# The low parts of the gate's weights made at the end of the first tile, unsplit gate products there, and a new vector order in every tile

## The chip, the cores and the metric

One core of one Trainium2 chip runs the program. The metric is the device time of the program in microseconds (us), the median of the runs shown. The engines have short names in the profile: PE is the matrix engine (PEld its loading of stationary operands), DVE the vector engine, ACT the scalar engine, POOL the GpSimd engine, SP the engine that issues most DMAs.

## The reference

`x` is (2, 4096, 512) in float32. Cut to what matters:

```python
xn = layernorm(x)
h = layernorm(xn) * gamma + beta
k, v, q = h @ Wk.T + bk, h @ Wv.T + bv, h @ Wq.T + bq     # 64, 512, 64 wide
W = 0                                                      # (512, 64) for each batch
for t in range(4096):                                      # a scan over time
    y[t] = W @ q[t]
    W = W - 0.01 * outer(W @ k[t] - v[t], k[t])
s = xn + y
xp = xn shifted by one time step (a zero row first)
xr, xk = mu_r * xn + (1 - mu_r) * xp, mu_k * xn + (1 - mu_k) * xp
gate = sigmoid(xr @ W_r.T)
f = gate * (square(relu(xk @ W_k.T)) @ W_v.T)
out = x + s * silu(f)
```

## The kernel before

The two batches are interleaved: 32 tiles (numbered 0 to 31) of 256 time steps each, even ones from one batch and odd ones from the other. Within a tile the scan is solved by chunks of 128 steps: a triangular system is inverted by six doubling levels, and a state (`s_ps`) is carried from one tile of a batch to the next one.

**Split products.** Each large product works on a pair of float32r operands, a high part (rounded, made by ACT) and a low part (the rest, made by DVE or POOL), with three matmuls for one product (`split_mm`: low by high, high by high, high by low). Weights are loaded once by DMA into buffers that are idle then (`WEIGHTS` names them): `W_r` into `gate_r` and `o`, `W_fv` into the two halves of `x_res`. ACT makes the high parts (`weight_high`), DVE and POOL the low ones (`weight_low`). In the first tile POOL makes both low halves of `W_r` (L462) between its first and second `v_low`, and then one half of `W_fv`; DVE makes the other half of `W_fv`.

**The order of the work** is written out by hand, once for each engine. Each engine has a `step(t)` that does tile t together with what is left of the tile before (`p`) and what the next one needs (`n`). The engines are held together by semaphores alone. The first tile has an order of its own on PE and ACT (`first_step`), and on DVE the argument `begun` picks other branches of `step`; the last tile (31) has its own order on every engine. Tiles 1 to 30 use the common `step`.

**Names that the change and the prediction touch.** On DVE: `masked` and `masked_rest` (L998 to L1023) make the masked blocks of the triangular system; `pick_factors(t, i)` (L1029) splits the running inverse for doubling level i and lets PE go on with `couple_blocks(t, i)` (a_ps, L1261); PE's result, copied by ACT (`turned_blocks`), feeds `double_blocks` on PE (x_ps, L1436), which releases the next `pick_factors`. `gate_mix` (L924, tile act) adds the shifted part to `xr`, `gate_low` (L840, tile xrT_lo) makes its low part, `normalise` (L899) makes `xn` of the next tile, `stats` (L884, L891) its mean and variance, `first_column` (L914) the carried column, `key_mix` and `key_low` the same for `xk`. `s_low`, `y_added` and `xn_rebuilt` belong to the tile before. `gated_mix` (L1069, tile g) multiplies gate and product. On ACT: `gate_part` starts `xr` in `act32`, `gate_high` makes its high part, `relu` (L664) overwrites `act32` with the relu of the k products, `squared` squares it, `tanh_r` makes the gate, `transposed` copies the transposed rows out of PSUM into `xt`. On POOL: `norm_scalars` (L398 to L411), `act_low` (L442), `xn_low` (L415), `output` (L448, L450), `keep_scalars` (L423). On PE: `r_part` (wr, xrT) makes the gate's products, `kv_half` (wfv, actT) the last ones, `k_half` (wfk, xkT) the ones before, `kq` (wkq, xnT) the first of a tile.

In the common step DVE runs `masked_rest(t)`, `gate_low(t, 0)`, `gate_low(t, 1)`, `first_column(n)`, `pick_factors(t, 2)`, `s_low(p, 0)`, `y_added(p, 0)`, `pick_factors(t, 3)`, and `relu(t, m)` waits for both `gate_low`s of its tile. `load_x_res` of the first two tiles waits for the low parts of `W_fv`, since `x_res` holds that weight until then.

## Time and profile before

| what | value |
|---|---|
| median of 3 runs | 1169.44 us (1168.8 to 1169.82) |
| the profiled execution's own time | 1168.62 us |
| its span in the profile | 1166.8 us |
| PE busy | 1145.1 us (98%) |
| PE weight load busy | 1000.5 us (86%) |
| DVE busy | 980.1 us (84%) |
| ACT busy | 662.4 us (57%) |
| POOL busy | 574.8 us (49%) |

The profile shows one execution. The span runs from its first to its last instruction; the execution's own time is 1.82 us longer. "Idle before" in square brackets is how long the engine sat idle ahead of an instruction, and what ended it. A row of PEld is the loading of a matmul's stationary operand, which overlaps the matmul before.

### The profile page before, as it was taken

The page shows a single profiled execution, that of the slowest core. Times are in us where ns is not written, and L with a number is a line of the kernel's source. Part 1 is how long each engine was busy: PE and PEld are TensorE (multiplying, and loading weights), DVE is VectorE, ACT ScalarE, POOL GpSimd, SP SyncE. Part 2 cuts the span into 40 slices and gives each one's busy share as a digit, 9 for nine tenths or more (in the row PEclk, how much of TensorE's full clock was granted, in tenths as well). Part 3 has the DMA queues.
Part 4 walks back from the last instruction along what each step waited for, and adds up shares of the span by engine and source line. Part 5 has one row for each costly group of instructions (what it writes and reads, how often), then busy time and mean ns, then how long its engine had stood idle before and what let it go on. Part 6 is the DMA issues. An engine that isn't in the chain of part 4 may idle for free.

```text
span 1166.8 us, 21404 instructions
## 1 busy us (share of the span) xinstructions
PE 1145.1 (98%) x6777; PEld 1000.5 (86%) x6777; DVE 980.1 (84%) x2117; ACT 662.4 (57%) x1466; POOL 574.8 (49%) x629
## 2 busy tenths in 40 slices
PE   7799999999999999999999999999999999999998
PEld 6688888888888888888888888888888888888886
DVE  8788888888888888888888888888888888888885
ACT  7555556555566555555555665555655555555553
POOL 2644455545555444555454555445564445554534
PEclk9899999999999999999999999999999999999999
DMA  5111110111101111101111101111011111011000
GB/s 201 37 46 55 46 53 22 45 54 45 54 20 52 45 54 45 54 18 54 45 54 45 45 27 45 54 45 54 18 54 45 54 45 54 18 54 45 32 31 37
DMA packets 29797, 55.39 MB, mean 47 GB/s; under 512 B 2384, under 2 KB 3024, under 8 KB 29776
## 3 DMA queue, kind: packets, MB, share of 16 engines
q1 hardware_dynamic: 28800, 54.53, 12.9%
q10 hardware_dynamic: 976, 0.60, 0.2%
q8 instruction: 10, 0.16, 0.1%
q14 instruction: 11, 0.09, 0.0%
HBM read 38.35 MB, written 16.78 MB: 47 GB/s over the span
## 4 chain that ended last, share of the span: by engine, by line
PE 77%; DVE 20%; issue 3%; ACT 0%; POOL 0%; POOLq 0%; DVEq 0%
PE f_ps L1261 55%; PE y_ps L1261 6%; PE a_ps L1261 5%; DVE z L1023 5%; DVE xrT_lo L840 4%; PE s_ps L1497 3%; PE x_ps L1436 3%; DVE qg L840 2%; PE f_ps L1295 1%; DVE ypick L1029 1%; DVE ypick L998 1%; DVE ypick L1011 1%; PE b_ps L1405 1%; PE a_ps L1405 1%; DVE kq L1000 1%
## 5 line engine op out<-in xcount | busy, mean ns | idle before, releaser
L427 POOL TENSOR_TENSOR v_lo<-v,v_hi 128x512 fp32r<-128x512 f32 x64 | 83.0, 1297 | 327.3 <-ACT v_hi L536 327.3
L1261 PE MATMUL f_ps<-xkT_hi,wfk_lo 128*128 128x256 f32 x512 | 150.0, 293 | 0.5 <-DVE v L981 0.5
L1029 DVE TENSOR_TENSOR ypick<-x_ps,pick 128x256 f32<-128x256 f32 x160 | 67.9, 425 | 92.3 <-PE x_ps L1436 89.5
L1261 PE MATMUL f_ps<-xkT_hi,wfk_hi 128*128 128x256 f32 x512 | 144.6, 282 | 0.0
L1261 PE MATMUL f_ps<-xkT_lo,wfk_hi 128*128 128x256 f32 x512 | 144.6, 282 | 0.0
L448 POOL TENSOR_TENSOR o<-o,g 128x512 f32<-128x512 f32 x62 | 86.0, 1387 | 104.9 <-DVE o L1082 104.9
L924 DVE SCALAR_TENSOR_TENSOR mix<-xt,rest_mu,mix 128x256 f32<-128x256 f32 x128 | 118.4, 947 | 7.3 <-ACT mix L536 7.3
L536 ACT ACTIVATE turn<-a_ps 128x128 f32<-128x128 f32 x192 | 55.4, 289 | 105.9 <-PE a_ps L1261 104.9
L1261 PE MATMUL f_ps<-wr_hi,xrT_lo 128*128 128x512 f32 x256 | 112.2, 438 | 0.0
L1261 PE MATMUL f_ps<-wfv_hi,actT_lo 128*128 128x512 f32 x256 | 108.3, 423 | 0.1
L1261 PE MATMUL f_ps<-wv_hi,xnT_lo 128*128 128x512 f32 x256 | 107.6, 420 | 0.0
L415 POOL TENSOR_TENSOR xnT_lo<-xt,xnT_hi 128x1024 fp32r<-128x1024 f32 x31 | 68.3, 2204 | 78.7 <-ACT xnT_hi L536 78.7
L442 POOL TENSOR_TENSOR actT_lo<-act,actT_hi 128x512 fp32r<-128x512 f32 x64 | 89.5, 1399 | 34.8 <-ACT actT_hi L672 34.4
L1261 PE MATMUL f_ps<-wr_lo,xrT_hi 128*128 128x512 f32 x256 | 101.1, 395 | 0.0
L1261 PE MATMUL f_ps<-wfv_lo,actT_hi 128*128 128x512 f32 x256 | 100.7, 393 | 0.0
L1261 PE MATMUL f_ps<-wv_lo,xnT_hi 128*128 128x512 f32 x256 | 100.6, 393 | 0.0
L1261 PE MATMUL f_ps<-wv_hi,xnT_hi 128*128 128x512 f32 x256 | 100.3, 392 | 0.0
L1261 PE MATMUL f_ps<-wfv_hi,actT_hi 128*128 128x512 f32 x256 | 99.9, 390 | 0.0
L1261 PE MATMUL f_ps<-wr_hi,xrT_hi 128*128 128x512 f32 x256 | 99.8, 390 | 0.0
L1261 PEld LDWEIGHTS f_ps<-xkT_hi,wfk_lo 128*128 128x128 f32 x512 | 97.7, 191 | 0.7 <-DVE v L981 0.7
L1261 PEld LDWEIGHTS f_ps<-xkT_hi,wfk_hi 128*128 128x128 f32 x512 | 97.9, 191 | 0.0
L1261 PEld LDWEIGHTS f_ps<-xkT_lo,wfk_hi 128*128 128x128 f32 x512 | 97.6, 191 | 0.0
(210 smaller groups left out, 3491.3 us busy)
## 6 DMA issues: line engine op xcount, KB each, us to landing
x_in<-x SPq DMA_DIRECT2D x32, 512.0 KB, 3.3
x_res<-x SPq DMA_DIRECT2D x32, 512.0 KB, 4.2
out<-o SPq DMA_DIRECT2D x64, 256.0 KB, 2.0
stage<-Wv_t SPq DMA_DIRECT2D x2, 512.0 KB, 7.5
g<-Wfk_t SPq DMA_DIRECT2D x2, 512.0 KB, 10.8
x_res<-Wfv_t SPq DMA_DIRECT2D x2, 512.0 KB, 13.6
gate_r<-Wr_t SPq DMA_DIRECT2D x1, 512.0 KB, 11.5
o<-Wr_t SPq DMA_DIRECT2D x1, 512.0 KB, 12.4
```

The costliest lines, as they stand in the source:

```text
L415: nc.gpsimd.tensor_tensor(xnT[1], xt[:, :, 1:TT + 1], xnT[0].bitcast(F32), ALU.subtract).then_inc(xnT_lo, 1)
L427: nc.gpsimd.tensor_tensor(v[t.par][1][:, j], v32, v[t.par][0][:, j].bitcast(F32), ALU.subtract).then_inc(v_lo, 1)
L442: nc.gpsimd.tensor_tensor(actT[1][:, half], act32[:, half], actT[0][:, half].bitcast(F32), ALU.subtract).then_inc(act_lo, 1)
L448: nc.gpsimd.tensor_tensor(o[:, j], o[:, j], g[:, p.par, j], ALU.mult).then_inc(gated, 1)
L536: return nc.scalar.activation(out_, in_, ACT.Copy, **kw)
L840: return V.tensor_tensor(out_, in_, hi.bitcast(F32), ALU.subtract)
L924: last = V.scalar_tensor_tensor(own[:, c], xt[:, c, 0:TT], rest_mu[:, mu, c:c + 1], own[:, c], ALU.mult, ALU.add)
L1023: V.tensor_tensor(z[:, 2:LEVELS + 1], z_sum.unsqueeze(1).to_broadcast([P, LEVELS - 1, C]), couple[:, 2:LEVELS + 1], ALU.mult).then_inc(z_c ...
L1029: V.tensor_tensor(ypick, x_ps[:, 0:C].unsqueeze(1).to_broadcast([P, 2, C]), pick[:, i - 1], ALU.mult).then_inc(picked, 1)
L1261: return nc.tensor.matmul(out_, lhsT, rhs, start=start, stop=stop)
L1436: nc.tensor.matmul(x_ps[:, 0:C], lastT, ox, start=False, stop=False, skip_group_check=True).then_inc(x_up, 1)
L1497: return nc.tensor.matmul(s_ps[p.par], lhsT, rhs, start=False, stop=False, skip_group_check=True)
```

## The change

The low parts of `W_r` are no longer made between the first tile's `v_low`s but at the end of POOL's first step. So that the first tile can do without them, its gate products are made from the unsplit float32 weights and the unsplit float32 rows (`raw`), by one float32 matmul where there were three float32r ones. `W_r` therefore waits in `x_res` and `W_fv` in `gate_r` and `o`; the squares of the first tile go to `g[:, 1]`, because `act32` must hold `xr` until the products are done. The first tile has no `gate_high` and no `gate_low` any more. In the first tile DVE runs `pick_factors(t, 2)` right after the statistics, and `normalise(n)` between the two `gate_mix`es. In the common step `gate_low(t, 1)` and `first_column(n)` move behind `y_added(p, 0)`, so that `pick_factors(t, 2)` follows `gate_low(t, 0)` at once; `relu(t, m)` waits for `gate_low(t, m)` alone.

```diff
-                   (wr, (gate_r, o)), (wfv, (x_res[:, 0], x_res[:, 1]))]
+                   (wr, (x_res[:, 0], x_res[:, 1])), (wfv, (gate_r, o))]
+        def raw(t):
+            return isinstance(t.pair, int) and t.off == 0
+        def squares(t):
+            return g[:, 1].rearrange("p j (c q) -> p (j c) q", q=TT) if raw(t) else act32
# SP, load_x_res
-                    sp.wait_ge((w_lo_pool, w_lo_dve)[t.off], (3, 7)[t.off])
+                    sp.wait_ge(w_lo_pool, (2, 3)[t.off])
+                    sp.wait_ge(r_mm, J)
# POOL, step
                 if main:
                     v_low(t, 0)
-                if first:
-                    pool.wait_ge(z_cut, 1)
-                    weight_low(3, 0)
-                    weight_low(3, 1)
                 if main:
                     v_low(t, 1)
                     at_low(t)
...
                 if nxt:
                     xn_low(n)
+                if first:
+                    weight_low(3, 0)
+                    weight_low(3, 1)
# ACT, relu, tanh_r, first_step
-                act.wait_ge(xr_lo, t.nth(2, 2))
+                if not raw(t):
+                    act.wait_ge(xr_lo, (t + -1).nth(2, m + 1))
+                if raw(t) and j == 0:
+                    act.wait_ge(w_lo_pool, 1)
-                gate_high(t, 0)
-                gate_high(t, 1)
# DVE, step
                 if begun:
                     masked_rest(t)
                     stats(n)
+                    pick_factors(t, 2)
                     gate_mix(t, 0)
+                    normalise(n)
                     gate_mix(t, 1)
-                    pick_factors(t, 2)
                 if prev:
                     qg_low(p)
                 if main and not begun:
                     masked_rest(t)
-                if main:
+                if main and not begun:
                     gate_low(t, 0)
+                    pick_factors(t, 2)
+                if prev:
+                    s_low(p, 0)
+                    y_added(p, 0)
+                if main and not begun:
                     gate_low(t, 1)
-                if begun:
-                    normalise(n)
                 if nxt:
                     first_column(n)
-                if main and not begun:
-                    pick_factors(t, 2)
-                if prev:
-                    s_low(p, 0)
-                    y_added(p, 0)
                 if main:
                     pick_factors(t, 3)
# PE, r_part and kv_half
-                        pe.wait_ge(xr_lo, t.nth(2, 2))
-                        if t.off == 0:
-                            pe.wait_ge(w_lo_pool, 2)
+                        if raw(t):
+                            pe.wait_ge(xr_mix, t.nth(2, 2))
+                            for h in range(2):
+                                pe.wait_ge(w_ld[3][h], 16)
+                        else:
+                            pe.wait_ge(xr_lo, (t + -1).nth(2, 2))
+                            if isinstance(t.pair, int) and t.off == 1:
+                                pe.wait_ge(w_lo_pool, 3)
+                    if raw(t):
+                        last = mm(f, act32[:, c, rows], WEIGHTS[3][1][c // HC][:, c % HC], c == 0, c == CC - 1)
+                    else:
+                        last = split_mm(f, cut(xrT, ALL, c, rows), cut(wr, ALL, c), c == 0, c == CC - 1)
-                        pe.wait_ge(w_lo_pool, 3)
+                        pe.wait_ge(w_lo_pool, 1)
```

## Rows read from the trace of the kernel before

**Rows 1.** Loading queue of PE, timeline: start, duration, instruction, idle before and releaser
```profile
38.47 0.50 PEld L1261 LDWEIGHTS a_ps<-ypick,z 128*128 128x128 f32 x2 [5.49 <-DVE ypick L1029]
74.83 0.30 PEld L1261 LDWEIGHTS a_ps<-ypick,z 128*128 128x128 f32 x2 [0.23 <-DVE ypick L1029]
...
1103.01 0.30 PEld L1261 LDWEIGHTS a_ps<-ypick,z 128*128 128x128 f32 x2 [0.27 <-DVE ypick L1029]
```

**Rows 2.** PE, timeline around level 2 of a common tile
```profile
145.26 0.28 PE L1261 MATMUL f_ps<-xkT_hi,wfk_hi 128*128 128x256 f32 x1
145.38 0.28 PE L1261 MATMUL f_ps<-xkT_lo,wfk_hi 128*128 128x256 f32 x1
145.73 0.49 PE L1261 MATMUL a_ps<-ypick,z 128*128 128x128 f32 x2
```

**Rows 3.** DVE, timeline of the same stretch
```profile
143.31 1.82 DVE L840 TENSOR_TENSOR xrT_lo<-act,xrT_hi 128x512 fp32r<-128x512 f32 x2
...
145.25 0.42 DVE L1029 TENSOR_TENSOR ypick<-x_ps,pick 128x256 f32<-128x256 f32 x1
...
148.34 0.42 DVE L1029 TENSOR_TENSOR ypick<-x_ps,pick 128x256 f32<-128x256 f32 x1 [1.15 <-PE x_ps L1436]
```

**Rows 4.** POOL, timeline of the same stretch
```profile
142.67 1.32 POOL L433 TENSOR_TENSOR ak<-kq,ak 128x256 fp32r<-128x256 f32 x1
```

**Rows 5.** PE, timeline of the first tile and the start of the next
```profile
18.46 3.59 PE L1261 MATMUL y_ps<-stage,z 128*128 128x512 f32 x8
...
38.47 0.80 PE L1261 MATMUL a_ps<-ypick,z 128*128 128x128 f32 x2 [5.28 <-DVE ypick L1029]
...
56.44 0.28 PE L1261 MATMUL f_ps<-xnT_hi,wkq_lo 128*128 128x256 f32 x1
...
60.07 0.33 PE L1443 MATMUL b_ps<-ident,ypick 128*128 128x128 f32 x1 [0.20 <-DVE ypick L1037]
```

**Rows 6.** DVE, timeline of the first tile
```profile
32.08 6.00 DVE L924 SCALAR_TENSOR_TENSOR act<-xt,rest_mu,act 128x256 f32<-128x256 f32 x4
...
39.86 0.99 DVE L899 TENSOR_SCALAR xn<-x_in,mv,st 128x512 f32<-128x512 f32 x2
...
43.18 2.17 DVE L840 TENSOR_TENSOR wfv_lo<-x_res,wfv_hi 128x1024 fp32r<-128x1024 f32 x1
...
53.56 0.69 DVE L1069 SCALAR_TENSOR_TENSOR g<-gate_r,f_ps 128x512 f32<-128x512 f32 x1
...
55.30 0.88 DVE L924 SCALAR_TENSOR_TENSOR act<-xt,rest_mu,act 128x256 f32<-128x256 f32 x2 [0.44 <-ACT act L536]
...
58.04 1.28 DVE L884 BATCH_NORM_STATS2 bn<-x_in 128x6 f32<-128x512 f32 x2
...
59.62 0.39 DVE L1037 TENSOR_TENSOR ypick<-x_ps,pick 128x256 f32<-128x256 f32 x1
```

**Rows 7.** POOL, timeline of the first tile
```profile
36.90 0.90 POOL L433 TENSOR_TENSOR ak<-kq,ak 128x256 fp32r<-128x256 f32 x1
...
38.22 0.69 POOL L400 TENSOR_TENSOR st<-st_tmp,small 128x2 f32<-128x2 f32 x1
...
41.91 2.37 POOL L462 TENSOR_TENSOR wfv_lo<-x_res,wfv_hi 128x1024 fp32r<-128x1024 f32 x1
...
48.30 2.20 POOL L415 TENSOR_TENSOR xnT_lo<-xt,xnT_hi 128x1024 fp32r<-128x1024 f32 x1 [0.53 <-ACT xnT_hi L536]
```

**Rows 8.** ACT, timeline of the first tile
```profile
42.06 0.60 ACT L536 ACTIVATE xt<-f_ps 128x512 f32<-128x512 f32 x1 [0.77 <-PE f_ps L1295]
...
45.58 1.69 ACT L536 ACTIVATE mix<-xt,cols 128x256 f32<-128x256 f32 x4
...
48.13 0.26 ACT L536 ACTIVATE turn<-a_ps 128x128 f32<-128x128 f32 x1
```

**Rows 9.** Busy time by stretch: each engine's us and count, granted clock, DMA share, GB/s
```profile
10.00:14.00 4.00, 2.72 (x21) 2.21 (x19) 3.80 (x10) 3.53 (x6) 2.46 (x3) 1.00 1.01 385
...
38.40:41.00 2.60, 0.89 (x3) 0.60 (x4) 2.50 (x7) 1.31 (x4) 2.36 (x6) 0.50 0.00 0
```

More of the change, by code:

```diff
@@ L441, in act_low @@
                     pool.wait_ge(kv_mm, t.nth(J, 0))
-                nc.gpsimd.tensor_tensor(actT[1][:, half], act32[:, half], actT[0][:, half].bitcast(F32),
+                nc.gpsimd.tensor_tensor(actT[1][:, half], squares(t)[:, half], actT[0][:, half].bitcast(F32),
                                         ALU.subtract).then_inc(act_lo, 1)
@@ L583, in gate_part @@
                     act.wait_ge(act_lo, n.nth(2, 0))
+                if isinstance(n.pair, int) and n.off == 1:
+                    act.wait_ge(r_mm, J)
                 for c in range(CC):
@@ L597, in gate_high @@
                 part = slice(m * HC, (m + 1) * HC)
-                if not (isinstance(n.pair, int) and n.off < 1):
-                    act.wait_ge(r_mm, n.nth(J, 0))
+                act.wait_ge(r_mm, n.nth(J, 0))
                 copy(xrT[0][:, part], act32[:, part]).then_inc(xr_hi, 1)
@@ L662, in relu @@
                     act.wait_ge(act_lo, t.nth(2, 0))
-                act.wait_ge(xr_lo, t.nth(2, 2))
-                nc.scalar.activation(act32[:, 2 * m:2 * m + 2], bank(t, f"k{m}").rearrange("p (c q) -> p c q", c=2), ACT.Relu).then_inc(relu_ev, 1)
+                if not raw(t):
+                    act.wait_ge(xr_lo, (t + -1).nth(2, m + 1))
+                nc.scalar.activation(squares(t)[:, 2 * m:2 * m + 2], bank(t, f"k{m}").rearrange("p (c q) -> p c q", c=2), ACT.Relu).then_inc(relu_ev, 1)
             def squared(t, m):
@@ L671, in squared @@
                     act.wait_ge(kv_mm, t.nth(J, 0))
-                nc.scalar.activation(actT[0][:, part], act32[:, part], ACT.Square).then_inc(act_hi, 1)
+                own = squares(t)[:, part]
+                nc.scalar.activation(actT[0][:, part], own, ACT.Square).then_inc(act_hi, 1)
                 act.wait_ge(act_hi, t.nth(2, m + 1))
-                nc.scalar.activation(act32[:, part], act32[:, part], ACT.Square).then_inc(square, 1)
+                nc.scalar.activation(own, own, ACT.Square).then_inc(square, 1)
             def tanh_r(t, j):
@@ L948, in gate_low @@
             def gate_low(n, m):
-                low(n, m, act32, xrT, xr_hi, xr_lo)
+                part = slice(m * HC, (m + 1) * HC)
+                dve.wait_ge(xr_hi, (n + -1).nth(2, m + 1))
+                rest(xrT[1][:, part], act32[:, part], xrT[0][:, part]).then_inc(xr_lo, 1)
             def kq_rows(t):
@@ L1123, in step @@
                     masked_rest(t)
-                if main:
+                if main and not begun:
                     gate_low(t, 0)
-                    gate_low(t, 1)
-                if begun:
-                    normalise(n)
-                if nxt:
-                    first_column(n)
-                if main and not begun:
                     pick_factors(t, 2)
@@ L1135, in step @@
                     y_added(p, 0)
+                if main and not begun:
+                    gate_low(t, 1)
+                if nxt:
+                    first_column(n)
                 if main:
@@ L1373, in r_part @@
                 for c in chunks:
-                    last = split_mm(f, cut(xrT, ALL, c, slice(j * C, (j + 1) * C)), cut(wr, ALL, c),
-                                    c == 0, c == CC - 1)
+                    rows = slice(j * C, (j + 1) * C)
+                    if raw(t):
+                        last = mm(f, act32[:, c, rows], WEIGHTS[3][1][c // HC][:, c % HC], c == 0, c == CC - 1)
+                    else:
+                        last = split_mm(f, cut(xrT, ALL, c, rows), cut(wr, ALL, c), c == 0, c == CC - 1)
                 if CC - 1 in chunks:
```

## The prediction

> **What bounds the kernel now.** I read the busy shares first (PE 98%, DVE 84%), then what PE and its loading queue waited for, then the timelines of all engines in the first tile and in one common tile. PE is the bound nearly everywhere, so only what shortens its idle time or its work counts. Its idle time lies in two places that the change touches.
>
> The first is the first tile. PE stands still for 5.28 us before `couple_blocks(0, 2)` at 38.47 [rows 5], because `pick_factors(0, 2)` comes behind `gate_mix` on DVE, and the four `gate_mix` instructions take 6.00 us, ending at 38.08 [rows 6]. A pair of the same shape takes 0.88 at 55.30 [rows 6]. The other 4.2 us is waiting for POOL: POOL is then making the low parts of `W_r` and what is queued behind them, and DVE ends 0.28 after POOL's at_low (36.90 + 0.90 = 37.80) [rows 7]. The half of `W_fv` shows the same: DVE's takes 2.17 from 43.18, POOL's runs until 44.28, and DVE ends 1.07 after that [rows 6, 7]. So such a DVE instruction that meets a running POOL instruction does its work after that has ended, and at each border between two POOL instructions one of DVE gets in. After the wait PE runs at a granted clock of 0.50 for a few us [rows 9], the lower of its levels.
>
> The second is small and comes in every common tile: the loading queue waits 0.23 to 0.27 us for `pick_factors(t, 2)` just ahead of `couple_blocks(t, 2)` in each of tiles 1 to 30, 74.83 the first and 1103.01 the last, 30 rows [rows 1]. PE's own starts agree: 256-column matmuls start 0.12 apart (145.26, 145.38), and the couple starts 0.35 after the last of them [rows 2].
>
> **Common tiles.** DVE runs both `gate_low`s from 143.31 to 145.13, then `pick_factors(2)` from 145.25 to 145.67 [rows 3]. The first `gate_low` waits for POOL's at_low, which ends at 143.99 [rows 4]; the two share the remaining 1.14, so the first ends near 144.55. Afterwards `pick_factors(2)` runs from about 144.6 to 145.0. PE wants it at about 145.4, so it has 0.4 in hand and the wait goes. Per tile 0.35 - 0.12 = 0.23; the couple's load, no longer hidden, adds a little, and I take 0.25. Bounds: 0.23, and 0.34 if all the spacing behind the couple, 0.33 against 0.22, is also won. 30 x 0.25 = 7.5 us (6.9 to 10.2). What is late next? `gate_low(1)`, `first_column`, and with them `relu(t, 1)` and the gate's products: `gate_low(1)` would end near 147.1 behind `s_low` and `y_added`, which take some 0.6 each. The k products for `relu(1)` are ready only at about 147.9, and the gate's products start at 150.6. `pick_factors(3)` starts at 148.34 after an idle time of 1.15 [rows 3], so nothing on PE waits for what has moved. `relu(0)`, `y_added` and POOL's `output` come some 0.5 to 0.7 earlier; nobody in PE's order waits for them sooner. Every later wait in the loop starts from PE, so it moves with PE. The waits added here (`relu(m)` on one half) are shorter ones than before: 0.
>
> **First tile.** I follow the after-order with durations of rows.
>
> DVE: the statistics end at 32.1 as now [rows 6]. `pick_factors(2)` 0.4 and its transpose follow, done at 32.8; PE's k products end at 33.2 and `couple_blocks(2)` follows at once: the 5.28 goes. Then `gate_mix(0)` 0.88 until 33.7. POOL's second v_low and at_low (1.3 + 0.90) are done by 32.7; the root step ends 1.1 later (38.22 + 0.69 = 38.91 against 37.80) [rows 7], at 33.8. `normalise` 1.0 until 34.8 [rows 6], `gate_mix(1)` until 35.6. PE's first transposes of tile 1 start at 34.85, after 1.5 us of idle time, and `couple_blocks(3)` at 36.15. Short idle times like this left the granted clock at 1.00 (the stretch from 10 to 14 holds one of 1.3) [rows 9]; at 0.50 PE would lose 1.1 more here. I take 0.
>
> PE then: a 512-column product from unsplit float32 costs at most 3.59 / 4 = 0.90 (eight records, two for each of four products), and 0.86 without the 0.16 that the last one's end reaches over the next instruction [rows 5]. Three split ones cost 3 x 0.23 = 0.69, by the distance of their starts in PE's timeline. Eight products: 6.9 instead of 5.5, +1.3 us. `r_part(0)` starts at 36.4 and runs two products at a time until 38.1. ACT sets the doublings: `transposed(1, 0)` now waits for `gate_mix(1)` (it overwrites `xt`) and starts at 35.65 instead of 42.06; everything behind it on ACT has its distances: `key_part` ends 5.2 later at 40.9, the fourth turned block 6.3 later at 42.0 [rows 8]. So the products end at 44.0 with gaps of 0.05 beside the doublings, and the `kv` products (5.6 and three couplings and doublings, as now) at 50.25. PE would be ready for `kq(1)` at 50.25 instead of 56.44 [rows 5]: 6.2 us won.
>
> POOL and DVE do not follow that fast. POOL: norm_scalars takes 4.1 (37.80 to 41.91) [rows 7], until 36.8. The half of `W_fv` waits for DVE's own half (started 36.4, 1.1 long) and ends at 39.8 (2.2 net). `act_low` twice (1.2 each) and `xn_low` 2.2 [rows 7], with a DVE instruction let in at each border, end at 45.1. The two halves of `W_r`, 2.25 each, end at 47.65 and 50.2. DVE can pass only one instruction at each border: `key_mix` at 41.05, 42.6, 45.1 and 47.65, and `key_low(0)` at 50.2, done at 50.8. `gated_mix(0)` stands behind it in DVE's queue, so it is done at 51.5 and `kq(1)`, which waits for it, starts at 51.55: 1.3 lost. From there POOL is idle and DVE goes by rows: `key_low` 0.6, `gate_mix` 0.8, `gated_mix` 0.65, `gate_mix` 0.8, the statistics and what stands until 59.62, 1.6 (58.04 to 59.62) [rows 6]; with `gated_mix(0)` at 50.85 that gives `inverse_done` at 55.8 and PE's `inverse_transposed(0)` 0.45 later, at 56.3. It stands at 60.07 now [rows 5]. The first tile is worth 60.07 - 56.3 = 3.8 us. PE waits some 2.6 us on the way in three pieces (for the first and second `gated_mix` and the inverse).
>
> The Trainium skill (SBUF — State Buffer, SBUF: two separate sides) says that the pair of ports that DVE shares with GpSimd is an exclusive lock held for the whole instruction, and not a split of bandwidth; the trace agrees, with the 0.28 above. If one shared the bandwidth instead and took `key_low` at its mean of 1.2, it would not wait for the last half of `W_r` at all, and the first tile would give 5 to 6 us.
>
> What is hidden: the loads of `x_res` now wait for the halves of `W_r` at 47.65 and 50.2. A load of 512 KB takes some 4 us in the page's list of DMA issues, so the first lands at 52, and `xn_rebuilt(0, 0)` wants it at about 59: 0. SP's queue: the load of x for tile 3, queued behind, waits for tile 2's `normalise` at about 60 anyway: 0. `keep_scalars(1)` ends at 50.7, wanted at 56.3: 0. The low parts of `W_r` are wanted by tile 1's products at about 76: 0. The new waits of `tanh_r`, `gate_part` and `gate_high` are for things long done: 0. The last tile keeps its order: 0, at most 0.2 won by the shorter `relu` wait. Without their cover, `x_res` at 59 has 7 us in hand, the rest more.
>
> **Sum.** 3.8 + 7.5 = 11.3 us. The profiled execution took 1168.62 (span 1166.8 and 1.8 around it), 0.8 below the median; 1168.62 - 11.3 = 1157.3, and against the median 1169.44 - 11.3 = 1158.1. The first tile may give 2.0 (lower clock in the transposes and another missed border) to 6.2 (no stall at `kq`), the common tiles 6.9 to 10.2.
>
> **Rivals.**
> A. Only the first tile counts: some other wait, the load behind `x_up` or `turned`, stands where the 0.25 was, and the common tiles stay at 35.46. For it: the profile names only the last wait, and the loading queue shows no other, so one of less than 0.1 may hide. Against: after the couple nothing is tight, 0.4 and more in hand. 1169.4 - 3.8 = 1165.6. Chance 0.10.
> B. The end of the first tile eats the gain: if `xk` is ready just after POOL's border at 41.05 instead of before, each `key_mix` slips by one POOL instruction, `pick_factors(5)` by 1.5, and the low clock comes on top. Then the first tile gives about 0 to 1: 1169.4 - 7.5 - 0.5 = 1161.4. Chance 0.12.
> C. Slower than before: `gate_low(1)` comes just as `y_added` releases POOL's `output`, two instructions of 1.3 each. If DVE gets in only behind both, `gate_low(1)` ends at 149.7 or later and `pick_factors(3)`, wanted by PE at 150.2, slips behind it. From an end at 149.7 PE waits; it costs more than the common tiles win when the end lies beyond 150.0. With 150.1, 30 x (0.5 - 0.25) = 7.5 lost, and 1169.4 + 7.5 - 3.8 = 1173.1. Against: POOL starts only after `y_added`'s signal, when DVE's next instruction has already begun, and between two POOL instructions DVE gets in everywhere in the first tile. Chance 0.03.
> D. The order does nothing that shows (DVE's `x_up` signal comes so late that `pick_factors(2)` starts as now, and the first tile ends where it did): 1169. Chance 0.03.
> My forecast has 0.72.
>
> **Numbers.** 0.2% is 2.3 us, about what a measurement of this kernel can tell from no change. Forecast, A and B are faster by more, but 0.01 of A's spread, which I give to no change: faster 0.93, within 0.2% 0.03 + 0.01, slower 0.03. Range: the forecast's own bounds 8.9 to 16.4 less, of which I doubt the upper end; down to 1154.5, and up to 1162.5 to take in B.
>
> **What would show it.** The loading queue has no 0.27 wait for `pick_factors(2)` in tiles 1 to 30, and a common tile takes 35.2 instead of 35.46. PE has no idle time over 2 us after 30; the transposes of tile 1 begin near 34.9; eight unsplit gate products take 6.9; POOL's halves of `W_r` end near 50; `kq(1)` starts near 51.5 behind `gated_mix(0)`, and `inverse_transposed(0)` near 56.3. A common tile of 35.46 would prove the larger half wrong, `kq(1)` at 50.3 or beyond 53 the smaller.

## The result, and the profile after

The changed kernel takes 1154.56 us, the median of 4 runs (1154.47 to 1154.64); the kernel before took 1169.42 (4 runs, 1168.8 to 1169.82). The ratio is 0.9874, with a 95% interval of 0.9858 to 0.9889: faster by 14.9 us, where 11.3 were forecast. The forecast of 1158.1 is 3.5 too high; the time lies only 0.06 inside the lower end of the range given, 1154.5.

The profiled execution took 1154.47, with a span of 1152.8, against 1168.62 and 1166.8 before. The difference of the spans, 14.0, is what the traces have to account for. This is the page of the changed kernel, its busy shares and its chain of waits by engine:

```profile
span 1152.8 us, 21385 instructions
PE 1138.1 (99%) x6769; PEld 996.0 (86%) x6769; DVE 1004.7 (87%) x2115; ACT 661.0 (57%) x1464; POOL 585.8 (51%) x629
PE 95%; DVE 3%; ACT 1%; issue 1%; POOL 1%; POOLq 0%; DVEq 0%; ACTq 0%
```

PE is busy for 7.0 us less than before, and the span is 14.0 shorter: half of what was won had been counted as busy. In a common tile of before the last k product's record ends at 145.66 and the couple starts at 145.73 [rows 2], so PE's rows show 0.07 of idle time where the change wins 0.32. The wait stood in the loading queue [rows 1]. (The Trainium skill, Trainium Kernel Development and Optimization, Performance Expectations, calls the matmuls' busy time a bad measure of how near a kernel is to its limit, since matmuls are pipelined; the 98% of before are a case of it.) DVE's busy time grew by 25 us, and that cost nothing: the 32 copies of `first_column` took 5.1 us in all before and take 38.3 now, because POOL holds them (more on this in the last section).

I divide the span by PE's `inverse_transposed`, which comes once in a tile (PE's timeline of the changed kernel; the first row is tile 0, the second tile 1, then tiles 30 and 31):

```profile
56.00 0.33 PE L1464 MATMUL b_ps<-ident,ypick 128*128 128x128 f32 x1 [0.75 <-DVE ypick L1051]
91.16 0.27 PE L1464 MATMUL b_ps<-ident,ypick 128*128 128x128 f32 x1
...
1110.00 0.27 PE L1464 MATMUL b_ps<-ident,ypick 128*128 128x128 f32 x1
1135.87 0.27 PE L1464 MATMUL b_ps<-ident,ypick 128*128 128x128 f32 x1
```

| stretch | before | after | difference | forecast |
|---|---|---|---|---|
| to the end of the first tile | 60.07 [rows 5] | 56.00 | -4.07 | -3.8 |
| 30 common tiles | 30 x 35.455 (60.07 to 1123.72) | 30 x 35.133 (56.00 to 1110.00) | -9.65 | -7.5 |
| last tile | 25.87 | 25.87 | 0 | 0 |
| from its inverse to the span's end | 17.21 | 16.93 | -0.28 | 0 |

The sum is 14.0. The medians differ by 14.86, which is 0.86 more: the profiled execution of before lay 0.80 below its median and that of the changed kernel 0.09, and 0.15 lies outside the spans.

**A common tile.** PE's timeline around level 2, in the tile after that of [rows 2]:

```profile
175.81 0.28 PE L1274 MATMUL f_ps<-xkT_lo,wfk_hi 128*128 128x256 f32 x1
175.93 0.39 PE L1274 MATMUL a_ps<-ypick,z 128*128 128x128 f32 x2
176.15 0.60 PE L1308 MATMUL f_ps<-ident,xn 128*128 128x128 f32 x4
```

The couple starts 0.12 after the last k product (0.35 before, [rows 2]) and the transposes start 0.22 after the couple. Before, they started 0.33 after it; the next row behind those of [rows 2] is

```profile
146.06 0.60 PE L1295 MATMUL f_ps<-ident,xn 128*128 128x128 f32 x4
```

Both spacings have shrunk, by 0.23 and 0.11. DVE in the same stretch, and POOL's `output`:

```profile
173.74 1.22 DVE L851 TENSOR_TENSOR xrT_lo<-act,xrT_hi 128x512 fp32r<-128x512 f32 x1
174.99 0.42 DVE L1043 TENSOR_TENSOR ypick<-x_ps,pick 128x256 f32<-128x256 f32 x1
...
176.86 0.67 DVE L851 TENSOR_TENSOR xrT_lo<-act,xrT_hi 128x512 fp32r<-128x512 f32 x1
177.45 1.26 DVE L925 COPY xt<-carry 128x4 f32<-128x4 f32 x1
178.63 0.41 DVE L1043 TENSOR_TENSOR ypick<-x_ps,pick 128x256 f32<-128x256 f32 x1
```

```profile
177.01 1.67 POOL L457 TENSOR_TENSOR o<-o,g 128x512 f32<-128x512 f32 x1 [2.60 <-DVE o L1096]
```

`gate_low(0)` takes 1.22, where the forecast gave it 1.24 (143.31 to about 144.55 in [rows 3]), and `pick_factors(2)` ends at 175.41, well ahead of the couple at 175.93. `gate_low(1)` at 176.86 takes 0.67: it got in before POOL's `output`, which starts at 177.01.

**The first tile.** PE's timeline; each wait of PE from 30 us to the inverse is here, the fourth being the 0.75 at 56.00 shown above. The four are 2.99 us in all:

```profile
34.84 0.66 PE L1308 MATMUL f_ps<-ident,xn 128*128 128x128 f32 x4 [1.42 <-DVE xn L910]
...
36.57 1.88 PE L1274 MATMUL f_ps<-x_res,act 128*128 128x512 f32 x4
...
44.82 0.49 PE L1274 MATMUL a_ps<-ypick,z 128*128 128x128 f32 x2 [0.50 <-DVE ypick L1043]
45.63 0.50 PE L1274 MATMUL f_ps<-wfv_hi,actT_lo 128*128 128x512 f32 x1 [0.32 <-ACT gate_r L694]
...
51.82 0.28 PE L1274 MATMUL f_ps<-xnT_hi,wkq_lo 128*128 128x256 f32 x1
```

Before, there were three, 7.12 us in all: 5.28 and 0.20 in [rows 5], and this one at tile 1's transposes:

```profile
40.91 1.12 PE L1295 MATMUL f_ps<-ident,xn 128*128 128x128 f32 x4 [1.64 <-DVE xn L899]
```

So 4.13 us of waiting are gone, and the first tile is 4.07 shorter. The unsplit products add 1.35 (6.87 for eight, where split ones take 8 x 0.69 = 5.52). By difference the lower clock of before had cost about 1.3; that is an estimate from these numbers. The clock now stays at its upper level, 1.00, through all of it (the windows of the changed kernel; the columns are those of [rows 9]):

```profile
33.00:38.00 5.00, 3.50 (x20) 2.21 (x18) 4.67 (x10) 2.99 (x7) 4.69 (x8) 1.00 0.32 107
38.00:41.00 3.00, 3.00 (x12) 1.57 (x11) 2.05 (x3) 2.97 (x9) 3.00 (x3) 1.00 0.00 0
```

DVE and POOL of the same stretch show where PE's waits come from:

```profile
36.46 2.95 DVE L851 TENSOR_TENSOR wfv_lo<-o,wfv_hi 128x1024 fp32r<-128x1024 f32 x1
...
41.06 3.38 DVE L935 SCALAR_TENSOR_TENSOR mix<-xt,rest_mu,mix 128x256 f32<-128x256 f32 x2 [0.97 <-ACT mix L544]
44.36 0.41 DVE L1043 TENSOR_TENSOR ypick<-x_ps,pick 128x256 f32<-128x256 f32 x1
...
50.02 0.68 DVE L1083 SCALAR_TENSOR_TENSOR g<-gate_r,f_ps 128x512 f32<-128x512 f32 x1
```

```profile
35.96 2.37 POOL L471 TENSOR_TENSOR wfv_lo<-gate_r,wfv_hi 128x1024 fp32r<-128x1024 f32 x1
38.28 3.50 POOL L451 TENSOR_TENSOR actT_lo<-g,actT_hi 128x512 fp32r<-128x512 f32 x2
41.98 2.17 POOL L424 TENSOR_TENSOR xnT_lo<-xt,xnT_hi 128x1024 fp32r<-128x1024 f32 x1 [0.20 <-ACT xnT_hi L544]
44.11 5.09 POOL L471 TENSOR_TENSOR wr_lo<-x_res,wr_hi 128x1024 fp32r<-128x1024 f32 x2
```

DVE's half of `W_fv` ends at 39.41, which is 1.08 after POOL's (35.96 + 2.37 = 38.33), the same 1.07 as in [rows 6, 7]. The two `key_mix` come ready at 41.0, in the middle of POOL's second `act_low`, and the second of them ends at 44.44, 0.29 after `xn_low` (44.15). `pick_factors(5)` stands behind them, and PE waits for it. (In a second profiled execution of the changed kernel, after_again below, the transposes start at 34.55 after a wait of 1.16, the wait for `pick_factors(5)` is 0.81, and the inverse comes at 56.02: single waits differ by some 0.3 between executions where the sum does not.)

### The profile page after: what moved, and what is told of

Its sections match the earlier page's. It is cut to its first block, busy times and chain, and to the rows that moved or that the text cites. A ratio compares the mean times of both kernels' runs of the same rounds, so it can differ in the third digit from the quotient of the medians.

```text
span 1152.8 us, 21385 instructions
## 1 busy us (share of the span) xinstructions
PE 1138.1 (99%) x6769; PEld 996.0 (86%) x6769; DVE 1004.7 (87%) x2115; ACT 661.0 (57%) x1464; POOL 585.8 (51%) x629
## 4 chain that ended last, share of the span: by engine, by line
PE 95%; DVE 3%; ACT 1%; issue 1%; POOL 1%; POOLq 0%; DVEq 0%; ACTq 0%
PE f_ps L1274 64%; PE y_ps L1274 9%; PE s_ps L1518 6%; PE a_ps L1274 5%; PE x_ps L1457 4%; PE f_ps L1308 2%; PE b_ps L1487 2%; PE b_ps L1426 1%; PE a_ps L1426 1%; PE f_ps L1328 1%; DVE mix L935 0%; PE b_ps L1464 0%; PE a_ps L1449 0%; POOL v_lo L436 0%; DVE bn L895 0%
## 5 line engine op out<-in xcount | busy, mean ns | idle before, releaser
L457 POOL TENSOR_TENSOR o<-o,g 128x512 f32<-128x512 f32 x62 | 97.1, 1566 | 84.4 <-DVE o L1096 84.4
L935 DVE SCALAR_TENSOR_TENSOR mix<-xt,rest_mu,mix 128x256 f32<-128x256 f32 x128 | 122.8, 982 | 7.5 <-ACT mix L544 7.5
L1274 PE MATMUL f_ps<-wr_hi,xrT_lo 128*128 128x512 f32 x248 | 108.4, 437 | 0.0
L451 POOL TENSOR_TENSOR actT_lo<-act,actT_hi 128x512 fp32r<-128x512 f32 x62 | 86.1, 1389 | 34.0 <-ACT actT_hi L683 33.5
L1274 PE MATMUL f_ps<-wr_lo,xrT_hi 128*128 128x512 f32 x248 | 98.0, 395 | 0.0
L1274 PE MATMUL f_ps<-wr_hi,xrT_hi 128*128 128x512 f32 x248 | 96.6, 389 | 0.0
```

Source lines behind the costliest of these rows:

```text
L451: nc.gpsimd.tensor_tensor(actT[1][:, half], squares(t)[:, half], actT[0][:, half].bitcast(F32), ALU.subtract).then_inc(act_lo, 1)
L457: nc.gpsimd.tensor_tensor(o[:, j], o[:, j], g[:, p.par, j], ALU.mult).then_inc(gated, 1)
L935: last = V.scalar_tensor_tensor(own[:, c], xt[:, c, 0:TT], rest_mu[:, mu, c:c + 1], own[:, c], ALU.mult, ALU.add)
L1274: return nc.tensor.matmul(out_, lhsT, rhs, start=start, stop=stop)
```

## The experiments

All runs of one group ran on the same chip beside the kernel before (1168.64 in the first group, 1168.88 in the second, 1169.3 in the third); ratios are against that.

### Which part brings what

**c_order**: the kernel before, with the common vector order alone; `relu` still waits for both `gate_low`s.

```diff
                 if main:
                     gate_low(t, 0)
-                    gate_low(t, 1)
-                if begun:
-                    normalise(n)
-                if nxt:
-                    first_column(n)
                 if main and not begun:
                     pick_factors(t, 2)
                 if prev:
                     s_low(p, 0)
                     y_added(p, 0)
+                if main:
+                    gate_low(t, 1)
+                if begun:
+                    normalise(n)
+                if nxt:
+                    first_column(n)
```

> The kernel before with one edit: in the common step gate_low(1) and first_column move behind y_added, while relu still waits for both gate_lows. Theory: pick_factors(2) comes early enough and its wait of 0.27 us goes, but relu(0) now waits for the gate_low(1) that stands behind s_low and y_added, and PE's second transposes wait for relu(0). In the trace before, relu(0) starts at 145.25 and those transposes at 146.06; it would start near 147.1 and they near 147.8, 1.7 us late, in each of 30 tiles: a common tile of about 36.9 us, 1213 us in all. Rival (the relu wait is covered, only the place of pick_factors counts): a common tile of 35.13, 1159.7 us.

Measured: 1231.94 us, ratio 1.0545 (1.0527 to 1.0563); 63 us slower than before. PE's timeline of it has such a wait in each of the 30 common tiles, 62.0 us in all:

```profile
152.22 0.63 PE L1296 MATMUL f_ps<-ident,xn 128*128 128x128 f32 x4 [2.07 <-ACT act L664]
```

`gate_low(1)` ends at 151.36, ACT's `relu(0)` starts at 151.47, and the transposes, which take over relu's bank, wait 2.07 us. The order is a gain only together with the shorter wait of `relu`: a wait for the second half, which was free as long as both halves were made early, costs two microseconds in each tile once the second half is late. The mechanism was expected; the loss is about 1.4 times the estimate (63 us against 44). A common tile takes 37.4 where 36.9 was expected, and in three of the 30 the granted clock fell after the wait (0.96 over the tile, 1.00 in the tile after it) and the tile took 38.9.

**c_both**: the same order, and `relu(t, m)` waits for its own half. **f_only**: the changed kernel with the common order put back, so that the first tile is changed and, in the common tiles, only `relu`'s wait for its own half.

```diff
# c_both, added to c_order
-                act.wait_ge(xr_lo, t.nth(2, 2))
+                act.wait_ge(xr_lo, t.nth(2, m + 1))
# f_only, against the changed kernel
                 if main and not begun:
                     gate_low(t, 0)
+                    gate_low(t, 1)
+                if nxt:
+                    first_column(n)
+                if main and not begun:
                     pick_factors(t, 2)
                 if prev:
                     s_low(p, 0)
                     y_added(p, 0)
-                if main and not begun:
-                    gate_low(t, 1)
-                if nxt:
-                    first_column(n)
```

> The kernel before with the common step of the changed one: gate_low(1) and first_column behind y_added, relu(m) waits for gate_low(m) alone; the first tile as before. Theory: a common tile of 35.13 instead of 35.46 us, 30 x 0.32 = 9.7 us less: 1159.7 us. Rival (the shorter common tile needs the first tile's change, for instance its earlier POOL): a common tile of 35.4 or more, 1168 us or more.

> The changed kernel with the DVE order of the common step put back (both gate_lows and first_column ahead of pick_factors(2)): the first tile's change alone. Theory: inverse_transposed(0) stays at 56.0 against 60.07, a common tile is 35.46 again: 4.1 us less than before and up to 0.3 at the end, 1165.2 us. Rival (the two parts are not additive): more than 1 us away from it.

Measured: c_both 1159.24, ratio 0.9916 (0.99 to 0.9933), 9.4 less than before, a common tile 35.12. f_only 1163.81, ratio 0.9958 (0.9941 to 0.9974), 4.8 less, a common tile 35.44, first inverse at 56.08, and the waits of the loading queue are back, 0.23 to 0.28 in all 30 common tiles (its timeline in f_only):

```profile
70.83 0.30 PEld L1274 LDWEIGHTS a_ps<-ypick,z 128*128 128x128 f32 x2 [0.23 <-DVE ypick L1043]
106.28 0.30 PEld L1274 LDWEIGHTS a_ps<-ypick,z 128*128 128x128 f32 x2 [0.27 <-DVE ypick L1043]
```

The 1165.2 expected of f_only was reckoned from another median of before; as a difference it was 4.4, and 4.8 was measured. Of these, at most 0.4 are the common tiles (30 x 0.013, where two executions of one kernel differ by 0.011): `relu`'s shorter wait brings that little without the new order. The two parts add up: 9.4 + 4.8 = 14.2, and the whole gave 14.3 in the second group. Rival A (only the first tile counts) and rival D fall with c_both, since a common tile takes 35.12 in it.

**c_late**: the changed kernel with one more DVE instruction ahead of `gate_low(0)` in the common tiles, a repetition of its subtraction into an idle buffer. Order and waits are the new ones, but `pick_factors(2)` and everything behind it on DVE is later by one instruction.

```diff
                 if main and not begun:
+                    dve.wait_ge(xr_hi, (t + -1).nth(2, 1))
+                    rest(stage[:, 0, :, 0:TT], act32[:, 0:HC], xrT[0][:, 0:HC])
                     gate_low(t, 0)
                     pick_factors(t, 2)
```

> The changed kernel with one more DVE instruction in every common tile, a copy of gate_low(0) into an idle buffer ahead of gate_low(0), so that pick_factors(2) comes some 0.6 us later. Theory: what a common tile gained hangs on whether pick_factors(2) ends before PE wants it. It ends at 175.41 in the changed kernel, the last matmul ahead of the couple starts at 175.81; with 0.6 more it ends 0.2 behind that start (0.29 behind in the kernel before). The couple then starts 0.26 to 0.30 instead of 0.12 behind, and 0.1 more is lost behind it where the couple's load is no longer hidden: a common tile of 35.37 to 35.42 instead of 35.13, 7 to 9 us more, about 1162. Rival (the early relu and y_added made the gain, not the place of pick_factors): these move by 0.6 too but stay covered, 1154.6.

Measured: 1163.22, ratio 0.9949 (0.9932 to 0.9966); a common tile takes 35.42, 0.29 more than in the changed kernel. The loading queue of c_late, and PE beside it:

```profile
177.05 0.30 PEld L1276 LDWEIGHTS a_ps<-ypick,z 128*128 128x128 f32 x2 [0.19 <-DVE ypick L1043]
```

```profile
176.78 0.28 PE L1276 MATMUL f_ps<-xkT_lo,wfk_hi 128*128 128x256 f32 x1
177.05 0.49 PE L1276 MATMUL a_ps<-ypick,z 128*128 128x128 f32 x2
177.40 0.63 PE L1310 MATMUL f_ps<-ident,xn 128*128 128x128 f32 x4
```

A visible wait of 0.19 widens the spacings from 0.12 and 0.22 to 0.27 and 0.35, by 0.28 together, and the tile by 0.29. The instructions behind it (`s_low`, `y_added`, `gate_low(1)`, `first_column`) are as late, and with them `relu`, but PE shows no wait for them and lost nothing elsewhere. So when `pick_factors(2)` ends decides what a common tile gains, and its price is both spacings.

**f_early**: the changed kernel, unsplit gate products and all, but POOL makes the halves of `W_r` between the `v_low`s as before (the counts in the waits on `w_lo_pool` follow this order).

```diff
                 if main:
                     v_low(t, 0)
+                if first:
+                    pool.wait_ge(z_cut, 1)
+                    weight_low(3, 0)
+                    weight_low(3, 1)
...
                 if nxt:
                     xn_low(n)
-                if first:
-                    weight_low(3, 0)
-                    weight_low(3, 1)
```

> The changed kernel with POOL's two halves of W_r put back between its v_lows (the unsplit gate products stay). Theory: the gain of the first tile comes from POOL's place for W_r, since norm_scalars, and behind it normalise and PE's transposes of tile 1, would wait for both halves again: transposes near 39.9 instead of 34.84, after more than 6 us of idle time and with a lower granted clock (about 1.1 more); against that the stalls of about 1 us in the kv stretch and 0.75 at inverse_transposed(0) shrink, because POOL is idle there. inverse_transposed(0) near 60, 1158.8 us. Rival (the unsplit products or the early pick_factors(2) carry the gain): 1154.6 to 1156 us.

Measured: 1159.28, ratio 0.9919 (0.9903 to 0.9936), and the first inverse at 60.75, later than the 60.07 of before. PE's timeline and the windows of f_early:

```profile
39.64 1.12 PE L1309 MATMUL f_ps<-ident,xn 128*128 128x128 f32 x4 [6.23 <-DVE xn L911]
```

```profile
38.00:41.00 3.00, 1.36 (x7) 1.36 (x8) 1.96 (x5) 0.21 (x1) 2.69 (x8) 0.50 0.09 27
```

Without the new place of POOL's two halves of `W_r` the first tile gives nothing. With them in the middle, one idle time of 6.23 remains and the granted clock falls to 0.50. The unsplit products alone win nothing; they are what allows the halves to be late. The early `pick_factors(2)` alone only moves the wait to the transposes; what it adds once the halves are late no run shows.

### What was left in the changed kernel

**after_again** is the changed kernel in the second group, for the comparison.

> The changed kernel again, as the measure for the three beside it on the same chip. Every theory: 0.9874 of the kernel before, as measured the first time.

Measured: 1154.63, ratio 0.9879 (0.9862 to 0.9895).

**wr1_next**: the second half of `W_r` in POOL's next step, right behind `norm_scalars(2)`.

```diff
                 if nxt and not first:
                     norm_scalars(n)
+                if isinstance(t.pair, int) and t.off == 1:
+                    weight_low(3, 1)
...
                 if first:
                     weight_low(3, 0)
-                    weight_low(3, 1)
```

> The changed kernel, with POOL making the second half of W_r's low part only in the next step, behind norm_scalars(2), where it sat idle from 58.85 to 61.74. Theory: in the changed kernel DVE's fourth key_mix of tile 1 (47.89, 1.59 us) waits for that half and everything behind it on DVE with it, up to inverse_transposed(0), where PE waits 0.75. Without it that key_mix takes 0.4, inverse_done comes 0.6 to 0.7 earlier and PE's wait goes: inverse_transposed(0) near 55.35 instead of 56.00, 0.6 us less in all. Rival (the half only changes its place, and now holds xn_rebuilt, normalise and bg_low of tile 1 for as long, which PE then waits for): no change within 0.2 us, or slower.

Measured: 1155.62, ratio 0.9887 (0.987 to 0.9903), 1.0 more than after_again. The first inverse comes 0.45 earlier (55.55), but tile 1 takes 36.76 instead of 35.16. DVE's timeline of wr1_next shows the half (POOL, 58.34 to 60.72) hold `xn_rebuilt`, and the pair of `normalise` behind it run late:

```profile
58.34 2.67 DVE L1091 TENSOR_SCALAR o<-x_res,st_keep 128x512 f32<-128x512 f32 x1
60.93 1.97 DVE L911 TENSOR_SCALAR xn<-x_in,mv,st 128x512 f32<-128x512 f32 x2
```

The first takes 2.67 where the same instruction takes 0.54 in the changed kernel (58.80) with nothing beside it, and ends 0.29 after POOL's. The pair then meets POOL's next `v_low` (61.29 to 62.62), takes 1.97 instead of 1.00 and ends 0.28 after that. PE waits 0.38 and 0.58 in this tile, where it had no wait. That is the rival named in the expectation.

**last_rest**: in the last tile, DVE makes `masked_rest` ahead of `qg_low`, and so before POOL's `v_low` begins.

```diff
             v_rows(t, 1)
-            qg_low(p)
             masked_rest(t)
+            qg_low(p)
```

> The changed kernel, with masked_rest ahead of qg_low in the last tile on DVE. Theory: in the last tile masked_rest (1120.45, 1.95 us) meets POOL's second v_low, and PE waits 1.06 for pick_factors(2) behind it; ahead of qg_low it runs before that v_low has begun, takes 0.8, and pick_factors(2) starts 1.2 earlier: 1.0 to 1.3 us less in all, if no later wait of the last tile (0.25, 0.25 and 0.69 in the loading queue) takes it back. Rival (the end of the kernel is set by the chain through the inverse and not by PE): 0 to 0.3 less.

Measured: 1153.32, ratio 0.9867 (0.9851 to 0.9884), 1.3 less than after_again, and all of it in the last tile (24.61 instead of 25.86). POOL's `v_low` starts at 1120.60 in last_rest, when `masked_rest` has ended, and at 1120.43 in the changed kernel, just ahead of it. DVE, first in last_rest, then in the changed kernel:

```profile
1119.78 0.81 DVE L1037 TENSOR_TENSOR z<-z_sum,couple 128x640 f32<-128x640 f32 x1
```

```profile
1120.45 1.95 DVE L1037 TENSOR_TENSOR z<-z_sum,couple 128x640 f32<-128x640 f32 x1
```

**best**: both edits, wr1_next's and last_rest's, and in the first tile the two `key_mix` on the two sides of `pick_factors(5)`.

```diff
                 if nxt:
-                    key_mix(n, 0)
+                    key_mix(n, 0, (0,) if begun else None)
                 if main:
                     pick_factors(t, 5)
+                if nxt and begun:
+                    key_mix(n, 0, (1,))
```

> The changed kernel with both edits of the two beside it, and in the first tile pick_factors(5) between the two instructions of key_mix(1, 0) instead of behind them. Theory: these two take 3.38 us from 41.06, each held by a POOL instruction, and PE waits 0.50 for pick_factors(5) behind them and 0.32 for tanh; with pick_factors(5) between them PE goes on 0.7 to 1.0 earlier, and since the fourth key_mix is free as well, inverse_transposed(0) comes at 54.5 to 54.9 instead of 56.00. Together with the last tile 2.3 to 2.7 us less than the changed kernel. Rival (DVE's own chain to inverse_done sets the place and not PE): no more than the sum of the two edits beside it.

Measured: 1154.4, ratio 0.9876 (0.986 to 0.9893), 0.2 less than after_again where 2.3 to 2.7 were expected. The two edits beside it give 0.3 less together (1.0 more and 1.3 less), so the split of `key_mix` gave nothing, as the rival said. PE's timeline of best:

```profile
45.71 0.50 PE L1277 MATMUL f_ps<-wfv_hi,actT_lo 128*128 128x512 f32 x1 [1.41 <-ACT gate_r L695]
```

The wait for `pick_factors(5)` is gone, and one of 1.41 stands at the next place. ACT works in order: `key_high(1, 0)` waits for the second `key_mix` until 44.54, and `tanh_r` stands behind it.

**wr1_stats**: the second half of `W_r` behind `keep_scalars(1)`, when DVE runs the statistics.

```diff
                 if first:
                     weight_low(3, 0)
-                    weight_low(3, 1)
...
                 if nxt:
                     keep_scalars(n)
+                if first:
+                    pool.wait_ge(xr_mix, n.nth(2, 2))
+                    weight_low(3, 1)
```

> The changed kernel with the second half of W_r's low part made by POOL while DVE runs the statistics at the end of the first tile (it waits for the last gate_mix of tile 1). Theory: DVE's instructions in that stretch read one operand from SBUF or PSUM and were not held by POOL before (stats 1.27 with POOL running), so this has the 0.5 that the half's absence gave at inverse_transposed(0) (55.5 instead of 56.0) and not the 1.6 that it cost in tile 1: 0.5 less than the changed kernel, 1154.1. Rival (norm_scalars(2) behind it comes too late for normalise, or kq_rows is held): 1154.6 or more.

Measured: 1154.52, ratio 0.9875 (0.9858 to 0.9891). The first inverse comes 0.48 earlier (55.52) and tile 1 takes 35.18, so nothing is lost there; but the total is that of the changed kernel within 0.1, where 1154.1 was expected. The trace says where the 0.48 went: a common tile takes 35.144 instead of 35.133, 0.31 in all, and the end behind the last inverse takes 17.23 instead of 16.93 (more on this end below). The first of these is no more than two executions of the changed kernel differ (35.133 and 35.122). The changed kernel did not run in this group.

**best3**: the edits of wr1_stats and last_rest and the split `key_mix` together, and ACT's `tanh_r(0, 0)` ahead of `key_high(1, 0)`, which takes away the wait that best had shown.

```diff
                 turned_blocks(t, 4)
-                key_high(n, 0)
                 tanh_r(t, 0)
+                key_high(n, 0)
                 turned_blocks(t, 5)
```

> The changed kernel with four edits: the half of W_r during the statistics; masked_rest ahead of qg_low in the last tile (1.3 less when alone); in the first tile pick_factors(5) between the two instructions of key_mix(1, 0), and on ACT tanh_r(0, 0) ahead of key_high(1, 0). Theory: with the last two together PE no longer waits for pick_factors(5) (0.8) nor for tanh (0.3; 1.4 where only the first of the two was made), so the kv products start near 44.3 instead of 45.7, DVE's queue behind pick_factors(6) moves with them, and inverse_transposed(0) comes near 54.2: 1.3 + 1.8 = 3.1 less than the changed kernel, about 1151.5. Rival (DVE's queue does not move with PE, since POOL holds it): 1.8 less, 1152.8.

Measured: 1152.1 us (1151.95 to 1152.28), ratio 0.9854 (0.9838 to 0.9871), the fastest of all: 2.5 less than the changed kernel and 17 less than before, between the 1151.5 expected and the 1152.8 of its rival. PE's timeline of best3 has no wait between the transposes and the inverse:

```profile
34.58 0.66 PE L1312 MATMUL f_ps<-ident,xn 128*128 128x128 f32 x4 [1.18 <-DVE xn L912]
54.30 0.33 PE L1468 MATMUL b_ps<-ident,ypick 128*128 128x128 f32 x1 [0.24 <-DVE ypick L1053]
```

The inverse is 1.7 earlier than in the changed kernel and the last tile 1.26 shorter; 2.5 of these 3.0 arrive; 0.23 of the rest is again the end behind the last inverse (17.16).

## Why the prediction was right, and where it was not

**The mechanism of the common tiles: right.** The loading queue's wait is gone, `gate_low(0)` took 1.22 where 1.24 was reckoned, and nothing that PE waits for came late behind it. c_both shows the part alone, c_late that it hangs on `pick_factors(2)`.

**The term for the common tiles: too small, and this is the main error.** The step was "0.35 - 0.12 = 0.23; the couple's load, no longer hidden, adds a little, and I take 0.25". Measured is 0.322 for each tile, near the upper bound of 0.34 that stood beside it, and 30 x 0.072 = 2.15 of the 2.85 us by which the profiled executions miss the 11.3. What followed the couple had also been late, 0.33 against 0.22; that is the row behind [rows 2], the prediction read it for its upper bound, and 0.34 was the better value to take. That the time still lies in the range, by 0.06, is luck: the sum of the prediction's own bounds goes down to 1153.0, and it doubted that end. The wait named in the trace (0.23 to 0.27) is less than what it costs (0.29 in c_late for a wait of 0.19).

**The new waits at nothing: right for the whole.** The prediction called `relu`'s wait for its own half a shorter wait worth 0. Alone it is nearly that (at most 0.013 for each tile in f_only), but the new order stands only with it: c_order shows 63 us lost for leaving it out, which the prediction did not say.

**The first tile: right in its sum (4.07 against 3.8), wrong on its way.** Right were the start of the transposes (34.84 against 34.85), the clock staying at 1.00, and the unsplit products (two take 1.71, from 36.57 to the next matmul at 38.28, and eight 6.87). The step that failed is the chain of POOL and DVE after it. `norm_scalars` took 3.5 (32.49 to 35.96), not the 4.1 of the row; so POOL's half of `W_fv` began before DVE's and not after it, and it ended at 38.3 instead of 39.8. POOL then ran 1 us ahead of the forecast, and the halves of `W_r` ended at 49.2 instead of 50.2. `xk` was ready at 40.96, between two borders: that is the mechanism of rival B, and it put `pick_factors(5)` at 44.36, 0.5 too late for PE. The 1.3 us stall forecast for `kq(1)` did not occur, since PE came there at 51.8 and not at 50.25. The `kv` products took 6.2 as reckoned (45.63 to 51.82), but they began at 45.63 where the forecast had 44.0: behind the waits of 0.50 and 0.32, the couple that starts between these, and gate products that ended some 0.2 late. The waits traded places, `kq(1)` started 0.3 from the forecast (51.82 against 51.55), and `inverse_transposed(0)` at 56.00 against 56.3. Rival B's price (0 to 1 won) was wrong: the low clock did not come, and the missed border took the place of the stall at `kq(1)` instead of adding to it. So it is partly luck that the sum came out within 0.3: POOL's earlier end and the missed border, neither of them forecast, nearly cancel.

**The lock between DVE and POOL: right**: an instruction of DVE that meets one of POOL does nearly all its work after POOL's has ended, and one gets in at each border. How long after POOL's end it ends goes with its own length: 0.29 for `xn_rebuilt` (0.54 alone), 0.54 for the first addition to the output in the last tile, shown below (0.69 alone), 0.69 for `masked_rest` in the last tile (0.81 alone), 1.08 for the half of `W_fv` (1.2 alone, by a subtraction of the same shape).

**Rival C** (slower, by `gate_low(1)` behind POOL's `output`): refuted. `gate_low(1)` started at 176.86 and POOL at 177.01. It was `first_column` that was held, to 178.7, and `pick_factors(3)` followed without a wait of PE.

**The last tile and the end.** The last tile kept its time, as forecast. The 0.28 behind it was not forecast. It lies in DVE's first addition to the output (before, then the changed kernel):

```profile
1161.86 1.13 DVE L1090 TENSOR_TENSOR o<-xn,o 128x512 f32<-128x512 f32 x1
```

```profile
1148.10 0.83 DVE L1104 TENSOR_TENSOR o<-xn,o 128x512 f32<-128x512 f32 x1
```

POOL's last addition holds it: it ends 0.55 and 0.54 after POOL's, which ends at 1162.44 and 1148.39. And POOL is earlier because its last multiplication starts 0.14 after ACT's result in the changed kernel (1145.72, ACT until 1145.58) and 0.46 after it before. The delay of about 0.46 is there in all six kernels in which POOL's first step has one more wait (before, c_order, c_both and f_early for `z_cut`, wr1_stats and best3 for `xr_mix`), and one of 0.14 or 0.15 in all seven traces of kernels without it. Why a wait in the first tile shifts an instruction in the last one stays open.

## What to carry to other kernels

Read the loading queue of PE for waits of 0.2 us that come in every tile, and price one by the spacings of PE's starts on both sides of the instruction, not by the wait that the trace names. When an order of instructions is changed, look first at the waits that name the last of several results: such a wait is free until the order moves one of them. When one engine's queue shares a port with another's, place the long instruction of the one where the other runs instructions that it does not hold, and expect each wait taken away to come up again at the next instruction of an in-order queue until that one is moved too.

## What the hardware showed that was not expected

A copy of 128 x 4 elements takes 0.17 alone (35.68 in the first tile) and 1.26 at 177.45, because POOL's `output` had begun at 177.01: it ends 0.03 after POOL's. But `pick_factors`, which reads one operand from PSUM, takes its usual 0.41 at 44.36, inside a half of `W_r` on POOL (from 44.11), and in wr1_stats the statistics take their usual time beside a POOL instruction (DVE, then POOL):

```profile
53.49 1.28 DVE L897 BATCH_NORM_STATS2 bn<-x_in 128x6 f32<-128x512 f32 x2
```

```profile
53.65 2.39 POOL L471 TENSOR_TENSOR wr_lo<-x_res,wr_hi 128x1024 fp32r<-128x1024 f32 x1 [6.56 <-DVE act L937]
```

So it is the kind of a DVE instruction and not its size that decides whether it is held. The Trainium skill (SBUF — State Buffer, SBUF: two separate sides) names the kinds: a DVE operation with two inputs in SBUF or in a mode that takes two ports. The trace agrees for the copy, for `xn_rebuilt` (0.54 against 2.67) and for the statistics at 1.28.

The low clock after an idle time does not last equally long. In the kernel before, the matmuls on `wr` after the 5.28 us stood 0.57 apart at first and were back at 0.22 to 0.23 from 44.31 on; in c_both, whose first tile differs by the shorter wait of `relu` alone, they stood 0.43 apart until 45.69, and its first inverse comes at 60.79 instead of 60.07 (the windows of before, then of c_both):

```profile
44.00:47.00 3.00, 3.00 (x17) 2.54 (x15) 2.09 (x3) 2.97 (x8) 3.00 (x3) 0.97 0.50 174
```

```profile
44.00:47.00 3.00, 3.00 (x12) 2.44 (x11) 1.88 (x3) 2.97 (x8) 3.00 (x3) 0.68 0.52 165
```

Of what the common order brings, this execution of c_both gives back 0.72 at this place. Each of the two timelines is one execution, so it is not shown that the kernels differ and not only the executions: the four runs of the kernel before beside the changed one spread over 1.0 us (1168.8 to 1169.82), those of the changed kernel, which has no such idle time, over 0.2. An idle time that lets the clock fall thus costs more than itself by an amount that is not the same each time, and a comparison of kernels that still have it carries some tenths of a us of that.
